# Square, rounded square and their difference moved between engines in the routed expert stage

### What is the reference?

```python
def _relu2(x):
    return jnp.square(jax.nn.relu(x))
...
topk_idx, topk_w = _router(x, gate_w, e_bias)
combine = jnp.zeros((T, N_EXPERTS), topk_w.dtype).at[jnp.arange(T)[:, None], topk_idx].add(topk_w)
h = _relu2(jnp.einsum('th,eih->tei', x, up_w))
h = h * combine[:, :, None]
moe_out = jnp.einsum('tei,ehi->th', h, down_w)
```

### What was edited?

ScalarE computes h as the square of r and hh as the same square written in float16, so it has two instructions of 128x512 a group where it had one. VectorE takes over hl = h - hh, at the end of its step for a group. GpSimd has no arithmetic left in the stage; its sends or adds are issued one after another with no work between them, from the stage's start. One semaphore falls away.

```diff
--- before.py
+++ after.py
@@ -1197,8 +1197,8 @@
         px = [pb(f"px{k}", [P, 2 * CH], f16, ph) for k in range(2)]
         z = [pb(f"z{k}", [P, CH], f32, ph) for k in range(2)]
         o = [[pb(f"o{n}{k}", [P, 2 * D], f32, ph) for k in range(2)] for n in range(2)]
-        (s_tr, s_xd, s_xa, s_wt, s_wc, s_z, s_r, s_h, s_hi, s_lo, s_dn, s_ye, s_x0, s_x1, s_x2, s_y0, s_y1, s_y2) = S = sems(
-            ph, "e_tr", "e_xd", "e_xa", "e_wt", "e_wc", "e_z", "e_r", "e_h", "e_hi", "e_lo", "e_dn", "e_ye",
+        (s_tr, s_xd, s_xa, s_wt, s_wc, s_z, s_r, s_hi, s_lo, s_dn, s_ye, s_x0, s_x1, s_x2, s_y0, s_y1, s_y2) = S = sems(
+            ph, "e_tr", "e_xd", "e_xa", "e_wt", "e_wc", "e_z", "e_r", "e_hi", "e_lo", "e_dn", "e_ye",
             "e_x0", "e_x1", "e_x2", "e_y0", "e_y1", "e_y2")
         s_x, s_y = [s_x0, s_x1, s_x2], [s_y0, s_y1, s_y2]
         s_acc, = sems(ph, "e_acc")
@@ -1284,10 +1284,12 @@
                         nc.scalar.activation(xt_[g % 2][:, 2:4, :], px[1][:, :].rearrange("p (q t) -> p q t", t=CH), ACT.Copy).then_inc(s_xa, 1)
                     if 1 <= s <= GROUPS:
                         d = s - 1
-                        act.wait_ge(s_h, d + 1)
+                        act.wait_ge(s_r, d + 1)
                         if d >= NB:
+                            act.wait_ge(s_lo, d - NB + 1)
                             act.wait_ge(s_dn, d - NB + 1)
-                        nc.scalar.activation(hh[d % NB][:, :], h[d % NB][:, :], ACT.Copy).then_inc(s_hi, 1)
+                        nc.scalar.activation(h[d % NB][:, :], r[d % NB][:, :], ACT.Square).then_inc(s_hi, 1)
+                        nc.scalar.activation(hh[d % NB][:, :], r[d % NB][:, :], ACT.Square).then_inc(s_hi, 1)
                     if s >= SKEW + 1:
                         d = s - SKEW - 1
                         act.wait_ge(s_dn, d + 1)
@@ -1317,24 +1319,11 @@
                                                  bass.IndirectOffsetOnAxis(slot[final % 2][:, i, k:k + 1], 0),
                                                  compute_op=ALU.add).then_inc(s_added[t], 16)
 
-                for s in range(GROUPS + 1):
-                    if s < GROUPS:
-                        pool.wait_ge(s_r, s + 1)
-                        if s >= NB:
-                            pool.wait_ge(s_lo, s - NB + 1)
-                            pool.wait_ge(s_hi, s - NB + 1)
-                        nc.gpsimd.tensor_tensor(h[s % NB][:, :], r[s % NB][:, :], r[s % NB][:, :], ALU.mult).then_inc(s_h, 1)
-                    if s >= 1:
-                        d = s - 1
-                        pool.wait_ge(s_hi, d + 1)
-                        if d >= NB:
-                            pool.wait_ge(s_dn, d - NB + 1)
-                        nc.gpsimd.tensor_tensor(hl[d % NB][:, :], h[d % NB][:, :], hh[d % NB][:, :], ALU.subtract).then_inc(s_lo, 1)
-                    for n in range(SENDS * s // (GROUPS + 1), SENDS * (s + 1) // (GROUPS + 1)):
-                        if sends:
-                            send(n)
-                        if adds:
-                            add(n)
+                for n in range(SENDS):
+                    if sends:
+                        send(n)
+                    if adds:
+                        add(n)
                 if sends:
                     pool.wait_ge(s_sent, 16 * SENDS * (b + 2))
                 norm.constants()
@@ -1369,10 +1358,16 @@
                         d = s - 1
                         dve.wait_ge(s_z, d + 1)
                         if d >= NB:
-                            dve.wait_ge(s_h, d - NB + 1)
+                            dve.wait_ge(s_hi, 2 * (d - NB + 1))
                         nc.vector.tensor_scalar(r[d % NB][:, :], z[d % 2][:, :], 0.0, H_SCALE ** 0.5 / W_UP, ALU.max, ALU.mult).then_inc(s_r, 1)
                     for n in range((s + 1) * TPC, min(s + 2, GROUPS) * TPC):
                         weights(n)
+                    if s >= 1:
+                        d = s - 1
+                        dve.wait_ge(s_hi, 2 * (d + 1))
+                        if d >= NB:
+                            dve.wait_ge(s_dn, d - NB + 1)
+                        nc.vector.tensor_tensor(hl[d % NB][:, :], h[d % NB][:, :], hh[d % NB][:, :], ALU.subtract).then_inc(s_lo, 1)
                 if final is not None:
                     norm.normalise(dve, s_added if adds else None)
         retire(S + [s_acc] + norm.S)
```

### Where does the old version spend its time?

How to read it: one execution, slowest core, us unless ns; L and a number is a source line. 1 busy time by engine, 2 the same in 40 slices (tenths; PEclk the granted TensorE clock), 3 DMA queues, 4 the chain that set the end, 5 groups by cost and what they waited for, 6 DMA issues and landing times. The chain is left out here.

```text
span 3632.6 us, 66525 instructions
## 1 busy us (share of the span) xinstructions
PE 2669.8 (73%) x23052; PEld 1299.4 (36%) x23052; DVE 2562.0 (71%) x5727; ACT 1834.7 (51%) x2933; POOL 1963.0 (54%) x1911
## 2 busy tenths in 40 slices
PE   5999987599997866699987767489898666466300
PEld 3222334322232565322232566322232455355200
DVE  6889845788993587889883578788884559577400
ACT  3467673346776345447665346446666335333200
POOL 5233345522324634435578535434578568599687
PEclk8689898768998999779897899778999899798755
DMA  1323333100001367111244367211144458688655
GB/s 63 118 105 114 131 133 136 52 24 32 37 33 43 131 208 207 53 43 73 62 58 61 128 193 213 88 47 64 58 62 59 140 166 263 222 190 200 167 76 82
DMA packets 251198, 393.62 MB, mean 108 GB/s; under 512 B 20976, under 2 KB 219888, under 8 KB 247792
## 3 DMA queue, kind: packets, MB, share of 16 engines
q1 hardware_dynamic: 173488, 263.50, 22.1%
q0 software_dynamic: 77376, 125.88, 15.5%
HBM read 201.08 MB, written 187.70 MB: 107 GB/s over the span
## 5 line engine op out<-in xcount | busy, mean ns | idle before, releaser
L777 DVE TENSOR_REDUCE mxp<-mx 128x1 f32<-128x512 f32 (+3 forms) x2560 | 1392.6, 604 | 232.5 <-PE mx L574 112.5
L680 ACT ACTIVATE pt<-sc 128x1024 f32<-128x1024 f32 (+3 forms) x1280 | 1096.4, 894 | 642.7 <-PE sc L600 636.9
L574 PE MATMUL mx<-ks,qs 48*128 48x512 f16 (+3 forms) x2560 | 842.3, 393 | 87.7 <-DVE mxp L777 56.6
L615 PE MATMUL pv<-pt,vs 128*32 128x512 f32 (+3 forms) x5120 | 662.1, 592 | 57.7 <-POOL pt L750 56.0
L750 POOL TENSOR_SCALAR_AFFINE_SELECT pt<-pt 128x512 f32<-128x512 f32 x256 | 196.4, 768 | 897.5 <-ACT pt L680 896.2
L600 PE MATMUL sc<-qs,ks 50*128 50x512 f16 (+3 forms) x2560 | 630.4, 375 | 46.7 <-ACT pt L680 29.2
L1350 DVE COPY wt<-w_all 128x1024 f16 x512 | 434.6, 867 | 130.4 <-issue 102.0
L574 PEld LDWEIGHTS mx<-ks,qs 48*128 48x128 f16 x2560 | 210.1, 96 | 810.5 <-DVE mxp L777 721.2
L1272 PE MATMUL o<-wt,hh 128*128 128x256 f16 x1024 | 193.6, 291 | 188.1 <-POOL hl L1332 188.1
L736 POOL DMA_INDIRECT acc<-y_slots,slot x192 | 298.6, 1555 | 48.2 <-issue 48.2
L727 POOL DMA_INDIRECT x_slots<-x_row,slot x288 | 278.4, 967 | 73.7 <-issue 73.7
(11 more groups left out here) (164 smaller groups left out, 3818.9 us busy)
## 6 DMA issues: line engine op xcount, KB each, us to landing
attn<-x_slots SPq DMA_DIRECT2D x128, 576.0 KB, 4.9
y_slots<-ys SPq DMA_DIRECT2D x128, 512.0 KB
x_slots<-empty SPq DMA_DIRECT2D x64, 576.0 KB, 4.9
w_all<-w_dram SPq DMA_DIRECT2D x16, 2304.0 KB, 19.8
w_dram<-w_out POOLq DMA_DIRECT2D x12, 768.0 KB, 4.0
xs<-xt SPq DMA_DIRECT2D x16, 512.0 KB, 4.3
xin<-x SPq DMA_DIRECT2D x16, 512.0 KB, 6.0
acc_dram<-x SPq DMA_DIRECT2D x4, 2048.0 KB, 6.2
```

The lines of the kernel that those rows point to most:

```text
L574: mm = nc.tensor.matmul(mx[at % NMX][:, 0:w], qs[lo:lo + M_ROW, q0:q0 + P], ks[lo:lo + M_ROW, kcol(c) + c0:kcol(c) + c0 + w], start=True, ...
L615: mm = nc.tensor.matmul(pv[32 * h:32 * h + 32, r:CH], vs[:, QGR[c], j, :], pt[k % NP][:, h, r:CH], start=(j == 0), stop=(k in ends), tile_ ...
L680: nc.scalar.activation(pt[k % NP][:, 2 * pair:2 * pair + 2, r:CH], sc[at % NSC][:, :, 0:CH - r], ACT.Exp, scale=DH ** -0.5).then_inc(s_ex, 1)
L777: nc.vector.reduce_max(mxp[c % 2][:, piece, col:col + 1], mx[at % NMX][:, 0:w], AX.X).then_inc(s_red, 1)
```

### How fast was the old version?

| | |
|---|---|
| median of the timed runs | 3629.24 us |
| profiled execution, its own time | 3634.83 us |
| its span | 3632.6 us |
| busy: PE, DVE, ACT, POOL | 2669.8, 2562.0, 1834.7, 1963.0 us |
| POOL h = r * r (L1326) | 128 times, 159.9 us in all, 1249 ns each |
| ACT hh (L1290) | 128 times, 80.6 us, 630 ns each |
| POOL sends in the third routed stage (L1307) | 96 times, median 1024 ns, 2951.9 to 3143.1 us |
| POOL adds in the fourth routed stage (L1316) | 96 times, median 1557 ns, 3178.7 to 3421.2 us |

### What was expected?

VectorE was to bound the first two routed stages, and crowded DMA engines the third and fourth once GpSimd was relieved. Gains of 0 + 18 + 30 = 48 us gave 3582 us, range 3550 to 3612 us.

### Did it help?

The kernel now needs 3.3% less time.

The kernel became faster: 3513.40 us, the median of 4 runs (3506.83 to 3514.88), against 3629.86 us before (4 runs); the ratio is 0.9673, 95% interval 0.9654 to 0.9693. The profiled execution took 3514.88 us, its span is 3513.1 us (3632.6 us before).

What follows compares the result with a forecast made beforehand.

Steps and rivals of the forecast that it cites:

- what paces the third and fourth stage: Third and fourth routed stages: GpSimd sets the pace, 5.9 us a group in the third and 7.3 us in the fourth.
- the 5.0 us of VectorE: Third and fourth routed stages: at VectorE's 5.0 us a group they would take 155 us instead of 183 and 226.
- the ceiling of DMA time: Fourth routed stage: 32 groups and 96 adds need about 202 us of full DMA time, with loss 210; gives back 20 us.
- The same discount on the third stage: Third routed stage: its DMA engines are crowded too, so it gives back only about 18 us.
- the fourth stage's tail: End of the fourth routed stage, where VectorE waits for the last adds: perhaps 10 us more given back.
- The first two stages: First two routed stages: VectorE sets the pace, r every 5.11 us; about as they are, a few us either way.
- an index read seemed to hold each back: VectorE's weight copies: 0.86 us from copy to copy with GpSimd silent, including a 0.43 us index gap; 0.75 us won a group.
- The difference on VectorE: VectorE's step for each group in the routed stages: making hl costs some 0.6 us, estimated from r's 0.68 us.
- The way by which it was to end slower: Index reads set the copies' period: first two stages +38 us, third gains some 5, adds nothing; 3660 us; slower had chance 0.08.
- The sum itself: Whole kernel: gains of 0 + 18 + 30 = 48 us, giving 3582 us.

### Why was the prediction right about the direction and wrong about the size?

The kernel went from 3629.86 to 3513.40 us, by 116 us. The main cause, shown for the fourth routed stage, which with its adds gave 67 of them, is this: in the third and fourth stage GpSimd had a square, a difference and three indirect transfers to do for each group, one after another, and ScalarE and TensorE waited for the first two. In the fourth stage a group took as long as GpSimd's list: 7.2 us from one r (VectorE's relu, which the square waits for) to the next, 7.4 us from one square to the next. With both operations elsewhere a group takes 4.9 us. The numbers that show it: 31 groups of the fourth stage took 223.7 us before and 150.7 after; they took 149.8 us with the arithmetic still on GpSimd and the adds issued behind the groups, and 163.9 us with GpSimd as full as before but no engine waiting for its arithmetic.

For the third stage (177.5 us before, 150.9 after) the split is open. GpSimd was hardly ever idle between its groups there either, and ScalarE waited for it in all 32, 96.7 us in total, and with the sends issued behind the groups they took 150.3 us. But with idle arithmetic and sends on GpSimd and nobody waiting they took 169.8 us. So of the 26.6 us some 8 went with the waiting alone, and the sharing of VectorE and GpSimd may have cost the rest.

Point by point:

- GpSimd was named as what paces the third and fourth stage. Right for the fourth, by the runs just named; in the third shown only in part.
- At the 5.0 us of VectorE these two stages were to take 155 us instead of 183 and 226. Right within 5 us: 150.9 and 150.7 us. (The 226 divides badly: its row holds 31 multiplies, so 30 periods of 7.5 us. By r the two stages took 177.5 and 223.7 us.) This term alone, without what was taken off it afterwards, would have come to about 100 us.
- The step that failed was the ceiling of DMA time. The forecast added the queues' busy times (3.7 us a group, 0.87 us an add) to 202 us of full DMA time, made 210 us of it as the least that the fourth stage could take, and so let the stage give back 20 us where the groups alone had promised 70. Measured after the change, the two queues' shares add up to 108% of a window of 150 us, 276 GB/s instead of 201, and the groups take 150.7 us. A share of busy time counts each queue's packets while they are under way, and those of two queues overlap here, so 100% of it was no limit. The queue time itself was about as forecast (a share of 1.03 over the 187 us from 3115 to 3302, so 193 us), but the groups did not have to last as long as the adds. From the first r of the stage to the last add the gain was 67.3 us, where the forecast had 30 in all.
- The same discount on the third stage was too large. It was to give 18 us; it gave 26.6 within the groups, and 10.9 more between its last r and the first of the next stage. Before, sends ran on until 3143.1 us, 16 us behind the last r; now the last is issued 34 us ahead of it. With the sends paced by the groups the way from one stage's first r to the next was 188.4 us, as short as the 189.3 of the change, so the early issue did not make this way shorter. It did shorten the gap: from last r to first r it was 49.3 us before, 43.1 with paced sends and 38.4 after, and VectorE's wait for the norm's constant, which is issued behind the sends, was 15.35, 6.40 and 2.44 us. But with all sends let go at once the groups took 5.6 us longer than paced. This gap was no term of the sum.
- Ten us more were to come from the fourth stage's tail, where VectorE waits for the last adds. Wrong in sign: the wait grew from 19.2 to 23.0 us. The groups now finish before the adds, which come 1.85 us apart in one stream; 96 of them, with waits of 11.1 us for earlier ones to land, run from 3115.2 to 3301.4 us, 186.2 us. With no groups beside them, in the run that issued them behind the groups, they took 175.9 us. So the stream of adds sets the length of the fourth stage now, and the loads and stores beside it account for some 10 us of it.
- The first two stages were to stay about as they are. Nearly: 31 groups took 144.7 and 146.0 us instead of 150.8 and 150.2, a gain of 10 us in all. The pace of 5.11 us was one period; the mean of 31 was 4.86, and 4.7 after. The copies were taken to come 0.86 us apart, because an index read seemed to hold each back; without GpSimd beside them three came in 1.17 us (at 1341.98). In the mean, with the idle time before it, a copy took 0.69 us in place of 0.91 (1290 to 1430 us), so four of them won 0.9 us a group where 0.75 was forecast. The difference on VectorE took 0.68 us, where 0.6 was assumed. With GpSimd's arithmetic put back and nobody waiting for it, those stages took 150.9 and 148.3 us, 2 to 6 us a stage more than without it.
- The way by which it was to end slower (the full price of the difference on VectorE and nothing gained in the fourth stage, 3660 us) did not occur: the first two stages got shorter and the fourth gained most.
- The sum itself comes to 3581 us and not 3582, which changes nothing.

Not shown: what sets the 4.7 us of a group now. In 150 us of the fourth stage (3120 to 3270) TensorE is busy for 114.1, VectorE for 112.8 and ScalarE for 102.2 us, so none is full, and most of VectorE's idle time before the copies is put down to nothing that the profile shows. Nor is it shown what the third stage, with idle work and sends on GpSimd, loses its 19 us to; the copies there took 647 ns in the mean instead of 433, and the difference 1035 instead of 685.

### What carries over to other kernels?

- Add up the in-order list of an engine that both computes and issues transfers, for each period and stage by stage. Where the list is longer than every other engine's, an operation that others wait for costs the stage its length and that of the transfers ahead of it, though the engine's share over the whole span (54% here) looks harmless.
- The shares of DMA queues were overlapping times here (108% together), not work on a resource of size 100%. Before a forecast is cut by such a ceiling, look for a stretch that moves more bytes a second.
- When the engine that paced a stage is relieved, ask what remains on it to the end. Here 96 adds still bind, and a constant of a few bytes issued behind them holds back the norm; issuing that constant ahead of them was not tried.

### What did the runs show of the hardware that was not expected?

- Two queues can show 108% of the DMA engines' time together (1.09 in the windows view of 3120 to 3270 us), at 276 GB/s; in the third stage it was 299 GB/s at 0.92.
- GpSimd's multiply of 128x512 took 1.05 us (median) in the third stage before, 1.15 in the first and 1.64 in the fourth, the same instruction each time. Its subtract took 1.33 us in the first and 1.74 in the fourth. Records of GpSimd overlap there: the multiply began 0.6 us before the add ahead of it had ended (3234.25 + 1.55 against 3235.24), and the subtract at 3236.24, before ScalarE had begun the hh that it reads (3236.90). So such a record can hold time spent waiting, and its length is not the operation's price.
- A weight copy of 128x1024 f16 took 424 ns in the mean with GpSimd silent (1290 to 1430 us after), 433 beside 89 sends (third stage) and 454 beside adds (3124 to 3275 us), and about twice that beside GpSimd's arithmetic (867 before): the transfers' issue slowed VectorE little.
